# One 512-column product for high and low weights in the down projection of a mixture of experts

**Profile.** The page is one execution under the profiler, slowest core; times in us unless marked ns, Lnnn a source line. Parts: engine busy times, 40 slices in busy tenths (PEclk is TensorE's granted clock), DMA queues, the critical chain, the costliest instruction groups (busy, mean ns, idle before and its releaser), DMA issues.

```text
span 1015.1 us, 23772 instructions
## 1 busy us (share of the span) xinstructions
PE 951.1 (94%) x6302; PEld 857.3 (84%) x6303; DVE 503.2 (50%) x1660; ACT 451.4 (44%) x939; POOL 633.1 (62%) x853
## 2 busy tenths in 40 slices
PE   6999999999961799999999999999999999999995
PEld 5999899999951688888888888888888888888884
DVE  4788889898874333333333333333333333333331
ACT  3666666666642243433443333433334433433432
POOL 2277777778766466666566665666566666656663
PEclk9999999999975799999999999999999999999998
DMA  9833233323244133333333333333333333333332
GB/s 323 268 107 95 84 93 94 91 87 93 84 129 111 26 54 57 52 53 55 55 53 52 52 56 51 52 57 52 52 57 54 54 52 56 52 52 54 54 52 32
DMA packets 67419, 77.64 MB, mean 76 GB/s; under 512 B 11076, under 2 KB 58336, under 8 KB 67392
## 3 DMA queue, kind: packets, MB, share of 16 engines
q0 software_dynamic: 30336, 36.10, 22.0%
q1 hardware_dynamic: 37056, 41.21, 13.1%
HBM read 40.28 MB, written 37.00 MB: 76 GB/s over the span
## 4 chain that ended last, share of the span: by engine, by line
DMA 37%; PE 26%; issue 18%; POOL 10%; ACT 4%; DVE 2%; POOLq 2%; SPq 0%; DVEq 0%; ACTq 0%
DMA out<-y,scatter_id 31%; PE bank L1037 18%; ACT y L774 4%; DMA table<-entry,row_u 4%; POOL table L561 3%; PE bank L1137 3%; POOL xg L630 2%; POOL out L644 2%; PE bank L1199 1%; POOL gather_id L627 1%; DMA x_in<-in_x 1%; DMA xg<-tokens,gather_id 1%; PE bank L1127 1%; PE bank L1146 1%; POOL rstd L599 1%
## 5 line engine op out<-in xcount | busy, mean ns | idle before, releaser
L644 POOL DMA_INDIRECT out<-y,scatter_id x135 | 215.6, 1597 | 148.5 <-ACT y L774 118.1
L1037 PE MATMUL bank<-up_hi,xgt_hi 128*128 x540 | 223.6, 414 | 1.0 <-DVE xgt_lo L1011 1.0
L1037 PE MATMUL bank<-up_hi,xgt_lo 128*128 x540 | 213.4, 395 | 0.0
L1037 PE MATMUL bank<-up_lo,xgt_hi 128*128 x540 | 212.7, 394 | 0.0
L1019 DVE TENSOR_TENSOR ht_lo<-bank,ht_hi 128x512 fp32r<-128x512 f32 x135 | 93.4, 692 | 240.4 <-ACT ht_hi L762 240.4
L630 POOL DMA_INDIRECT xg<-tokens,gather_id x135 | 134.9, 999 | 116.1 <-POOL gather_id L627 109.9
L1023 DVE TENSOR_TENSOR h<-bank,h 128x512 f32<-128x512 f32 x135 | 93.4, 691 | 187.0 <-PE bank L1037 187.0
L1037 PE MATMUL bank<-w_hi,ht_hi 128*128 x540 | 163.8, 303 | 3.3 <-issue 1.8
L561 POOL DMA_INDIRECT table<-entry,row_u x128 | 140.1, 1095 | 41.5 <-issue 36.3
L1037 PE MATMUL bank<-w_hi,ht_lo 128*128 x540 | 152.7, 283 | 0.0
L1037 PE MATMUL bank<-w_lo,ht_hi 128*128 x540 | 152.5, 282 | 0.0
(11 more groups left out here) (142 smaller groups left out, 1829.8 us busy)
## 6 DMA issues: line engine op xcount, KB each, us to landing
x_in<-in_x SPq DMA_DIRECT2D x32, 256.0 KB, 3.4
up_raw<-in_w SPq DMA_DIRECT2D x16, 512.0 KB, 7.0
out<-x SPq DMA_DIRECT2D x32, 256.0 KB, 2.2
tokens<-xn SPq DMA_DIRECT2D x32, 256.0 KB, 4.2
w_raw<-in_w SPq DMA_DIRECT2D x8, 512.0 KB, 6.1
xg<-tokens,gather_id POOLq DMA_INDIRECT x135, 2.8
out<-y,scatter_id POOLq DMA_INDIRECT x135, 3.8
table<-blank SPq DMA_DIRECT2D x4, 520.0 KB, 6.5
```

Of the source, the lines that this page charges most:

```text
L644: pool.indirect_dma_start(out[:, :], bass.IndirectOffsetOnAxis(scatter_id[:, q:q + 1], 0), y[:, q, :], None, compute_op=ALU.add).then_inc( ...
L1037: mm = pe.matmul(out_ps, left[a], right[b], start=(first and i == 0), stop=(last and i == 2))
```

**Starting point.**

| what | before |
|---|---|
| median of 3 runs (range) | 1021.27 us (1020.13 to 1027.28) |
| span of the profiled execution | 1015.1 us |
| TensorE matmuls busy, from 600 us to 800 us | 198.77 us of 200.00 |
| granted TensorE clock there, share of full speed | 1.00 |
| VectorE, ScalarE, GpSimd busy there | 71.48, 78.66, 122.59 us |
| mean of one VectorE subtraction xgt_lo (128x256, reads PSUM) | 424 ns |
| indirect gather of xg, from issue to landing, median | 2.8 us |
| indirect add of y, from issue to landing, median | 3.8 us |

**Task.**

```python
def body(y, expert):
    w1, w3, w2, g = expert
    h = jax.nn.silu(xt @ w1) * (xt @ w3)
    return (y + g[:, None] * (h @ w2), None)
...
x = x + _L0_gnn_ref(_layernorm(x, axis=-1), adj, L0_gnn_Wq, L0_gnn_Wk, L0_gnn_Wv)
x = x + _L0_ffn_ref(_layernorm(x, axis=-1), L0_ffn_Wg, L0_ffn_bg, L0_ffn_W1, L0_ffn_W3, L0_ffn_W2)
```

**Change tried.** The high and low weights of w2 become the two halves of one tile. For each of the four 128-row pieces of h, one matmul with the high part of h as its stationary factor meets both halves (2 x 256 = 512 columns) and fills a whole PSUM bank; a second one, low part by high weights, adds to the first half. ScalarE scales the first half, and VectorE multiplies the second half by the gates and adds it to y.

```diff
-        w2_hi, w2_lo, w2_raw = weights("w2", Area(down_at, 2 * DOWN), DOWN // 4)
+        w2 = Area(down_at, 2 * DOWN)("w2", [P, 2, DOWN // 4], F32R)
+        w2_hi, w2_lo = w2[:, 0, :], w2[:, 1, :]
+        w2_raw = Area(down_at + DOWN, DOWN)("w2_raw", [P, DOWN // 4])
...
-        down_ps = bank[4][:, 0:D]
+        down_ps = bank[4][:, :].rearrange("p (k d) -> p k d", k=2)
...
                     wait(act, down_done, d.value(1, 1))
                     wait(act, y_added, (d - 1).value(16))
-                    act.activation(y[:, d.place(2), :], down_ps, ACT.Copy,
-                                   scale=gates[:, bass.ds(d.value(), 1)]).then_inc(y_ready, 1)
+                    act.activation(y[:, d.place(2), :], down_ps[:, 0, :], ACT.Copy,
+                                   scale=gates[:, bass.ds(d.value(), 1)]).then_inc(yhi_ready, 1)
...
                 if (s + 1).within(SLOTS):
                     transposed(s + 1)
+                if d.within(SLOTS):
+                    wait(dve, yhi_ready, d.value(1, 1))
+                    dve.scalar_tensor_tensor(y[:, d.place(2), :], down_ps[:, 1, :], gates[:, bass.ds(d.value(), 1)],
+                                             y[:, d.place(2), :], ALU.mult, ALU.add).then_inc(y_ready, 1)
...
                     for c in range(HC):
                         cols = bass.ds(w + c * D, D)
-                        mm = product(down_ps, (ht_hi[:, c, :], ht_lo[:, c, :]), (w2_hi[:, cols], w2_lo[:, cols]),
-                                     c == 0, c == HC - 1)
+                        pe.matmul(down_ps, ht_hi[:, c, :], w2[:, :, cols], start=(c == 0), stop=False)
+                        mm = pe.matmul(down_ps[:, 0, :], ht_lo[:, c, :], w2[:, 0, cols], start=False,
+                                       stop=(c == HC - 1))
                     mm.then_inc(down_done, 1)
```

More of the change, by code:

```diff
@@ L388, in graph_and_experts @@
         down_done = sem("down_done")
+        yhi_ready = sem("yhi_ready")
         y_ready = sem("y_ready")
```

**Predicted.** The prediction took TensorE's matmuls in the expert loop to bound the kernel. About 6 us saved by fewer products and 0.5 us added by a later last slot gave 1015.5 us, between 1008 and 1024.

**Outcome.** The kernel now needs 2.3% more time.

The kernel became slower: 1044.80 us (median of 4 runs, 1043.57 to 1045.74) against 1022.08 us for the kernel before in the same comparison (4 runs, 1020.13 to 1027.28). The ratio is 1.0228, with a 95% interval of 1.0190 to 1.0265. That is 22.7 us, or 0.17 us for each of the 135 slots. The span of the profiled execution went from 1015.1 to 1042.5 us.

The account below looks back on a forecast made before the run.

Parts of the forecast that it names:

- What sets the pace: In the expert loop TensorE sets the pace: matmuls busy 198.77 of 200.00 us, 4.85 us to a slot.
- The gain of the products: Down projection on TensorE: four matmuls and four weight loads fewer save 0.04 to 0.05 us a slot, about 6 us.
- The delay of y: VectorE's added 128x256 operation, some 0.42 us, makes y ready about 0.47 us later.
- The slack of the gathered tokens: Between the gather's landing at about 704.5 and TensorE's transposes at 705.46: 0.9 us, of which some 0.4 stay.
- The way to the other side: Later y pushes the gather past its slack, TensorE waits at transposes: 0.2 us a slot, about 1042 us; chance 0.13.
- VectorE and the PSUM bank: VectorE is busy only 71 of 200 us; the next down projection waits for y three microseconds later, with room.
- GpSimd's own round: GpSimd's work plus 0.84 us in the expert loop: about 4.7 us, just below the new 4.81 us.

**Why the prediction was wrong.**

**What sets the pace.** The prediction took TensorE's work to set the pace, with 4.85 us to a slot. That held for the kernel before in most slots, but a second loop lay just beneath it: down product, y, indirect add, gather, landing, and the down product two slots on. After the change that loop sets the pace, and the mean slot from 450 to 950 us went from 4.90 to 5.08 us.

**The gain of the products.** Four matmuls and four weight loads fewer were to give 0.04 to 0.05 us a slot, 6 us in all. The sign was right and the size about twice too large: the down projection went from 1.52 to 1.50 us, which over 135 slots is 2.7 us. From start to start a pair of products took 0.352 us on average where three of 256 columns take 0.36, which saves 0.03 us with four pairs; and the first product of a slot took 0.09 us longer than its like, where before it took 0.08 longer. With the products alone changed and VectorE's addition left out, the kernel took 1018.14 against 1020.05 us, a difference within the interval (ratio 0.9964 to 1.0006). The Trainium skill, "TensorE: Matmul & The Clock Gate", section "Wait — 56ns, not 53.3ns?", gives the start-to-start of a warm matmul as columns over 2.4 GHz plus 2.5 ns, so 216 ns for 512 columns and, by the same formula, an estimate of 109 ns for 256. This trace, of fp32r operands at a granted clock of 1.00, has 230 and 120 ns, and the measurement decides.

**The delay of y.** It was put at 0.47 us. From the start of y to the indirect add it measured 0.59 us more on average, and 0.62 in the usual slot (1.94 against 1.32): the operation takes 0.484 us, not 0.42, and starts about 0.14 us after ScalarE's y ends (700.10 to 700.24 us).

**The slack of the gathered tokens: here the forecast failed.** The prediction had landing at 704.5 and transposes at 705.46, "0.9 us of slack, of which some 0.4 stay". It took the transposes to be the first thing that needs the landing. But behind the transposes' wait, in TensorE's program order, stands the load of the next weight index into a register, and behind that the address of the down product. The load started 0.14 us after the landing in both kernels, and the down product never followed it by less than 0.65 us. From the landing to the down product there were 1.07 us in the usual slot before (about 704.5 to 705.60 in the slot that the prediction read), of which 0.79 are needed: a slack of 0.3 us, half of the delay. With the 0.2 us that this step gave on average used up, the rest of the delay came back as 0.18 us a slot. Of that the views of the page and of the waits have only the word "issue"; the control instructions had to be asked for by their line.

**The main cause of the 22.7 us** is thus that the addition stands between y and GpSimd's add, and its delay runs through the gather and the landing into TensorE's held-back index load, and so into the start of the down projection. It was shown from several sides, each beside the kernel before at 1020.05 us. With the old products and only a VectorE operation of that size in that place, the kernel took 1048.14 us. With the changed kernel as it is, and only the index load put ahead of the wait for the tokens, it took 1019.08 us. With the changed kernel and only the gather issued one add earlier, it took 1015.13 us, of which a part is that it also absorbs pauses of GpSimd that cost the kernel before 0.05 us a slot.

**The way to the other side** had been named, with a chance of 0.13 for a slowdown of over 1%: the later y pushes the gather past its slack, 0.2 us a slot, 1042 us, against 1044.8 measured. The link was right. The 0.2 us was not worked out from any row, so that the number comes close (0.18 measured) is partly luck. The place was wrong: it expected TensorE to wait for the tokens at each transpose, while the waits for tokens rose only from 3.0 to 5.2 us in 500 us, and the holes before the down product from 2.7 to 16.1.

**VectorE and the PSUM bank.** That VectorE has room, and that the next down product does not wait for y, was right: with the gather issued earlier, y was as late and TensorE was busy for 200.00 of 200 us. GpSimd's own round was put at about 4.7 us and is 4.78 us in that run, less than TensorE's 4.83 but only by 0.05 us.

**What to carry to other kernels.**

An operation on an engine with half of its time free can still cost time in every round of a loop, if what it delays leads round to the busy engine: here 0.59 us of delay cost some 0.17 us in each of 135 slots. Before one is put behind an engine's result, follow that result through every queue that works in order, here the add, the gather behind it, and the register load behind a wait, until it comes back, and compare the sum of the loop with the pace of the busy engine. Where little slack is left, take the links apart first: put loads of registers ahead of waits that they don't need, and issue what fetches ahead before what stores behind.

**What the runs showed of the hardware.**

TensorE's load of a register from memory took 0.30 us and did not run ahead of the transposes that stood before it and waited on a semaphore: it started 0.14 us behind that semaphore's last update on average, even where (in the kernel before, 704.6 against 705.46 us) the engine still had 0.8 us of other matmuls to do before those transposes. Put ahead of that wait, it ran over 2 us earlier (702.5 us, with the transposes' weights loaded at 704.71). The profile counts no busy time for it and no wait; what it cost appears as "issue" at the next product.

GpSimd's round of two copies of indices, one gather and one add took 4.78 us where nothing else held it. In about five of a hundred rounds, in the kernel before and with the gather issued earlier, it took 5.7 us or more, for a cause that is not shown.
